# A tokenizer front that turns x on VectorE in 32x32 blocks and multiplies by the adjacency in four row tiles

## The chip, the core and the metric

The kernel runs on one core of a Trainium2 chip. The metric is device time in microseconds (us), the median of three executions. PE is the matmul engine (PEld its weight loads), DVE the vector engine, ACT the scalar engine, POOL the GpSimd engine and SP the engine that issues most DMAs; the five run their own instruction lists and wait for each other on semaphores. SBUF is the on-chip memory of 128 partitions, PSUM the memory into which PE writes, in banks of 512 float32 columns.

## The reference

The whole model has a tokenizer, one attention layer and one mixture-of-experts layer. Only the tokenizer changes here:

```python
# x: (256, 256, 207), adj: (207, 207), w1: (16, 64), w2: (64, 16), wp: (16 * 207, 512)
xg = x.reshape(b, p, s2, f).transpose(0, 1, 3, 2)          # p = 16, s2 = 16
h = jax.nn.gelu(jnp.einsum('nm,bpmd->bpnd', adj, xg) @ w1, approximate=False)
g = jnp.einsum('nm,bpnd->bpmd', adj, h) @ w2
out = g.reshape(b, p, f * s2) @ wp
```

A token is one of 256 x 16 = 4096 pairs (b, p). It has 207 nodes (m) and 16 patch positions (d). The second product by adj is folded into the weights: wfold = adj times wp over the nodes, computed once, so that out = (gelu(y @ w1) @ w2) @ wfold with y = adj times x.

## The kernel before

The tokenizer (`tokenizer_block`) has two stages.

**Front.** It computes y for all tokens and stores it to DRAM (`y_dram`), and computes wfold. It goes over 16 blocks of 256 tokens, each of 8 groups of two patch positions (DG). Per group, PE turns x (L298: 8 transposes of 128x128, 2 windows of nodes x 2 positions x 2 halves of the tokens, into `ps_xT`); ACT copies the turned x into the high part of `xT` (L434, rounding to fp32r) and DVE subtracts it for the low part (L532); PE multiplies by the adjacency (L324: for each half j of the output nodes, 128 and 80, two windows x three products high-high, high-low, low-high, 12 matmuls of 512 columns); ACT copies the first half of y out of `ps_adj` (L440), DVE the second (L540); SP stores y in quarters of a block (L178). The turn of the next group stands in PE's list ahead of the adjacency of this one. POOL issues the loads of x in halves of a block (L238) and of wp (L248). In the first 8 blocks there are two folds per block (L333: 4 matmuls in full float32, each of two passes, which the trace counts as 8). Their result is split into a high part (ACT, L448) and a low part (DVE, L546), and both are stored to `wfold_dram` (L186).

**Main.** Over 16 blocks of 256 tokens and 13 steps per block (two chunks of 128 rows of (node, position) each), the loop body being two blocks: ACT and DVE split y into high and low (L478, L598), PE expands by w1 in four row tiles of 32 rows (L376: 3 products x 4 tiles), ACT applies gelu (L487, two halves of 1024 columns), PE contracts by w2 (L386), ACT and DVE split g (L495, L604), PE projects by wfold (L401: 12 matmuls). SP loads y of each block (L191) and, at the seam, wfold in its two parts (L197), in the pieces that `LOADS` lists. The order on each engine is written out by hand: at step i PE does expand(i + 2), contract(i + 1), project(i).

Attention and experts follow; nothing of them changes.

Of the kernel before, what the change touches and what calls it, by code (L numbers as in the profile page):

```python
# [32 lines left out]
DG = 2  # L33
GROUPS = PATCH // DG
HALF = GROUPS // 2
FOLD_BLOCKS = BLOCKS // 2
PAIR = 2 * TB
STEPS = CHUNKS // 2
WINDOWS = 2

# [28 lines left out]
def tokenizer_block(nc, x, adj, wp, w1, w2, wfold_dram, y_dram, h_dram, ident, stats):  # L69


    x_tok = x.rearrange("b (p s) f -> (b p) s f", s=PATCH)
    wp_rows = wp.rearrange("(m e) n -> m e n", e=PATCH)
    wfold_rows = wfold_dram.rearrange("r (m e) n -> r m e n", e=PATCH)
    h_rows = h_dram.rearrange("(b s p) n -> b p s n", p=P, s=SUBS)
    y_rows = y_dram.rearrange("b n s t -> b (n s) t").rearrange("b (c p) t -> b p c t", p=P)

    LOADS = ((0, 6), (6, 14), (14, 20), (20, CHUNKS))
    FIRST = LOADS[0][1]
    QUADS4 = 4  # L80
    ALL = BLOCKS * STEPS

    with ExitStack() as ctx:
# [13 lines left out]
        y_turned = sb("y_turned", [P, CHUNKS, TB])  # L97
        y_split = sb("y_split", [P, 2, PARTS, PAIR], F32R)
        hidden = sb("hidden", [P, 2, QUADS4, PAIR])
        g_sb = sb("g_sb", [P, 2, PARTS, PAIR], F32R)  # L100
        h_out = sb("h_out", [P, 2, SUBS, D])
        wfold_a = sb("wfold_a", [P, PARTS, FIRST, D], F32R)

        with ExitStack() as front:
            x_in = sb("x_in", [P, 2, SUBS, 2 * HALF, NODES], of=front)
            xT = sb("xT", [P, 2, PARTS, WINDOWS, PAIR], F32R, of=front)
            y_out = sb("y_out", [P, 2, 2, 2, DG, TB], of=front)
            wfold_out = sb("wfold_out", [P, 2, 2, PARTS, D], F32R, of=front)
            wp_in = sb("wp_in", [P, 2, WINDOWS, D], of=front)
            adjT = sb("adjT", [P, PARTS, WINDOWS, NPAD], F32R, of=front)  # L110
            adj_rows = sb("adj_rows", [P, 2, NODES], of=front)
            adj_fold = sb("adj_fold", [P, WINDOWS, NPAD], of=front)
            ps_xT = psum("ps_xT", [P, 2, WINDOWS, BANK], of=front)
            ps_adj = psum("ps_adj", [P, 2, 2, BANK], of=front)
        wfold_b = sb("wfold_b", [P, PARTS, CHUNKS - FIRST, D], F32R)
        ps_hid = psum("ps_hid", [P, QUADS4, BANK])
        ps_g = psum("ps_g", [P, 2, BANK])
        ps_h = psum("ps_h", [P, SUBS, BANK])

        adj_loaded = sem("adj_loaded")  # L120
        fold_cleared = sem("fold_cleared")
        fold_adj_loaded = sem("fold_adj_loaded")
        adj_fold_ready = sem("adj_fold_ready")
        ident_ready = sem("ident_ready")
        cleared = sem("cleared")
        small_loaded = sem("small_loaded")
        adj_turned = sem("adj_turned")
        adjT_copied = sem("adjT_copied")
        adjT_whole = sem("adjT_whole")
# [5 lines left out]
        adj_done = sem("adj_done")  # L135
        y_copied = [sem(f"y_copied{j}") for j in range(2)]
        y_stored = [sem(f"y_stored{s}") for s in range(2)]
        wp_loaded = [sem(f"wp_loaded{s}") for s in range(2)]
        fold_done = sem("fold_done")
        fold_high = sem("fold_high")  # L140
        fold_copied = sem("fold_copied")
        fold_stored = [sem(f"fold_stored{s}") for s in range(2)]

        wfold_loaded = [sem(f"wfold_loaded{s}") for s in range(len(LOADS))]
        y_loaded = [sem(f"y_loaded{s}") for s in range(len(LOADS))]
# [11 lines left out]

        PLAIN = tuple(("group", dg) for dg in range(GROUPS))
        MIXED = PLAIN[:HALF] + (("fold", 0),) + PLAIN[HALF:] + (("fold", 1),)

        def uses(with_fold):
            return MIXED if with_fold else PLAIN

# [5 lines left out]

        with nc.Block() as block:  # L170
            @block.sync
            def _(sp):
                def store_y_quarter(b, n):

                    sp.wait_ge(y_copied[0], GROUPS * b + 2 * n + 2)
                    sp.wait_ge(y_copied[1], GROUPS * b + 2 * n + 2)
# [5 lines left out]
                def store_fold(b, i):  # L182
                    sp.wait_ge(fold_copied, 4 * b + 2 * i + 2)
                    for j, (n0, nn) in enumerate(NODE_SPLIT):
                        for r in range(PARTS):
                            sp.dma_start(wfold_rows[r, n0:n0 + nn, bass.ds(2 * b + i, 1), :].squeeze(1),  # L186
                                         high(wfold_out[0:nn, i, j, r])).then_inc(fold_stored[i], 16)
# [1555 lines left out]
```

## Time and profile before

| | us |
|---|---|
| median of 3 runs | 2511.67 (2510.98 to 2512.27) |
| the profiled execution | 2513.7 |
| its span, first to last instruction | 2512.2 |
| PE busy | 2357.2 (94%) |
| ACT busy | 1221.1 (49%) |
| DVE busy | 1113.9 (44%) |
| DMA moved | 308.34 MB |

The front fills the first 545 us or so, main the time to about 1577 us. Busy times are sums over instructions of the profiled execution; a matmul's end is modelled, so that matmuls that follow each other overlap in the timeline, and the distance between two starts tells what one costs. In the timeline, instructions of one line that follow each other are merged into one row with their count.

### The profile page before, as it was taken

How to read it: one execution, taken by the hardware profiler on the slowest of the kernel's cores; microseconds unless marked ns; L12 is line 12 of the kernel's file. 1: busy time of each engine (PE TensorE's matmuls, PEld its weight loads, DVE VectorE, ACT ScalarE, POOL GpSimd, SP SyncE). 2: the span in 40 equal slices, each digit the busy share in tenths (PEclk: the TensorE clock that was granted, in tenths of full speed). 3: DMA queues.
4: the chain of work that ended last, by engine and by line, in shares of the span. 5: the costliest groups of instructions: out<-in, count | busy, mean ns of one | idle time of the engine just before them, and what ended most of it. 6: DMA issues, size and time to landing. Idle time of an engine off the chain costs nothing. (4 is left out here: it accounts for less than half of the span.)

```text
span 2512.2 us, 36906 instructions
## 1 busy us (share of the span) xinstructions
PE 2357.2 (94%) x13286; PEld 1584.5 (63%) x13286; DVE 1113.9 (44%) x1916; ACT 1221.1 (49%) x1882; POOL 278.0 (11%) x279
## 2 busy tenths in 40 slices
PE   8999999989999999999999999598999774999998
PEld 6676777755555555555555555366666443888886
DVE  4555555532222222222222222367776743555553
ACT  3444444446665655566565665222222122666664
POOL 2111000000000000000000000201000001444442
PEclk9999999989999999999999999799999886999999
DMA  7777766684122111121122110400000033667664
GB/s 244 271 259 272 240 238 241 219 293 163 64 64 64 64 64 56 63 63 61 54 63 64 63 64 9 181 17 17 17 17 34 17 151 126 168 189 200 178 188 88
DMA packets 147329, 308.34 MB, mean 123 GB/s; under 512 B 10277, under 2 KB 64152, under 8 KB 147224
## 3 DMA queue, kind: packets, MB, share of 16 engines
q1 hardware_dynamic: 118296, 202.06, 24.1%
q0 software_dynamic: 28928, 104.72, 13.9%
q8 instruction: 85, 1.39, 0.2%
q14 instruction: 20, 0.16, 0.0%
HBM read 196.64 MB, written 110.10 MB: 122 GB/s over the span
## 5 line engine op out<-in xcount | busy, mean ns | idle before, releaser
L487 ACT ACTIVATE hidden<-ps_hid 128x1024 f32<-128x1024 f32 x416 | 403.7, 1022 | 381.2 <-PE ps_hid L376 381.2
L401 PE MATMUL ps_h<-wfold_b,g_sb 128*128 128x512 f32 x1920 | 484.6, 401 | 0.0
L401 PEld LDWEIGHTS ps_h<-wfold_b,g_sb 128*128 128x128 f32 x1920 | 347.9, 188 | 202.9 <-issue 133.3
L604 DVE TENSOR_TENSOR g_sb<-ps_g,g_sb 128x512 fp32r<-128x512 f32 x208 | 143.9, 692 | 712.9 <-ACT g_sb L495 712.9
L324 PE MATMUL ps_adj<-xT,adjT 128*128 128x512 f32 (+1 forms) x1536 | 389.9, 403 | 6.2 <-DVE xT L532 6.2
L324 PEld LDWEIGHTS ps_adj<-xT,adjT 128*128 128x128 f32 (+1 forms) x1536 | 250.3, 170 | 89.4 <-DVE xT L532 6.4
L386 PE MATMUL ps_g<-hidden,w2pair 128*32 128x512 f32 x1664 | 226.0, 616 | 0.0
L376 PE MATMUL ps_hid<-y_split,w1t 32*128 32x512 f32 x2496 | 202.6, 427 | 13.2 <-issue 9.3
L434 ACT CAST xT<-ps_xT 128x512 fp32r<-128x512 f32 x256 | 137.8, 590 | 143.4 <-PE ps_xT L298 143.4
L1543 PE MATMUL ps_hid<-pickedT,w_sb 128*128 128x512 f32 x768 | 191.6, 399 | 1.6 <-DVE pickedT L1652 1.6
L532 DVE TENSOR_TENSOR xT<-ps_xT,xT 128x512 fp32r<-128x512 f32 x256 | 164.9, 685 | 41.1 <-ACT xT L434 41.1
L1557 PE MATMUL ps_out<-w_sb,hiddenT 128*128 128x512 f32 x768 | 179.5, 392 | 0.1
L540 DVE COPY y_out<-ps_adj 80x512 f32<-80x512 f32 x128 | 87.9, 687 | 178.1 <-PE ps_adj L324 168.7
L376 PEld LDWEIGHTS ps_hid<-y_split,w1t 32*128 32x128 f32 x2496 | 104.7, 184 | 96.1 <-issue 72.4
L1557 PEld LDWEIGHTS ps_out<-w_sb,hiddenT 128*128 128x128 f32 x768 | 142.0, 188 | 31.5 <-DVE hiddenT L1646 2.7
L1543 PEld LDWEIGHTS ps_hid<-pickedT,w_sb 128*128 128x128 f32 x768 | 142.1, 190 | 30.5 <-issue 2.0
L401 PE MATMUL ps_h<-wfold_a,g_sb 128*128 128x512 f32 x576 | 148.2, 406 | 0.0
L401 PEld LDWEIGHTS ps_h<-wfold_a,g_sb 128*128 128x128 f32 x576 | 106.4, 192 | 65.1 <-issue 43.6
L598 DVE TENSOR_TENSOR y_split<-y_turned,y_split 128x512 fp32r<-128x512 f32 x208 | 141.6, 681 | 3.0 <-ACT y_split L478 3.0
L298 PEld LDWEIGHTS ps_xT<-ident,x_in 128*128 128x128 f32 x1024 | 121.3, 142 | 32.0 <-issue 9.0
L298 PE MATMUL ps_xT<-ident,x_in 128*128 128x128 f32 x1024 | 134.2, 275 | 3.7 <-DMA x_in<-in_x 3.7
L478 ACT CAST y_split<-y_turned 128x512 fp32r<-128x512 f32 x208 | 133.6, 643 | 0.0
(145 smaller groups left out, 2429.5 us busy)
## 6 DMA issues: line engine op xcount, KB each, us to landing
x_in<-in_x POOLq DMA_DIRECT2D x64, 828.0 KB, 8.7
y_turned<-y_dram SPq DMA_DIRECT2D x48, 768.0 KB, 4.6
y_dram<-y_out SPq DMA_DIRECT2D x64, 512.0 KB, 3.4
w_in<-in_L_ffn_w SPq DMA_DIRECT2D x32, 1024.0 KB, 6.4
y_dram<-y_out SPq DMA_DIRECT2D x64, 320.0 KB, 4.2
y_turned<-y_dram SPq DMA_DIRECT2D x16, 1024.0 KB, 5.4
wp_in<-in_L_tok_wp POOLq DMA_DIRECT2D x32, 256.0 KB, 3.9
wfold_dram<-wfold_out SPq DMA_DIRECT2D x32, 256.0 KB, 3.9
```

The lines of the kernel that those rows point to most:

```text
L298: last = nc.tensor.transpose(ps_xT[:, dg % 2, c, e * TB + s * P:e * TB + (s + 1) * P], x_in[:, dg // HALF, s, DG * (dg % HALF) + e, M_STAR ...
L324: last = nc.tensor.matmul(ps_adj[0:nn, at % 2, j, :], adjT[:, a, c, n0:n0 + nn], xT[:, dg % 2, v, c, :], start=(n == 0), stop=(n == len(te ...
L376: last = nc.tensor.matmul(ps_hid[:, q, :], w1t[rows, a, :], y_split[rows, u, v, :], start=(n == 0), stop=(n == len(PRODUCTS) - 1))
L386: last = nc.tensor.matmul(ps_g[32 * q:32 * q + 32, u, :], w2pair[:], hidden[:, u, q, :], start=True, stop=True)
L401: last = nc.tensor.matmul(ps_h[:, s, :], g_sb[:, u, a, cols], wfold_at(v, 2 * n + c), start=(n == 0 and c == 0 and m == 0), stop=(n == STE ...
L434: nc.scalar.copy(xT[:, dg % 2, PART_HIGH, c, :], ps_xT[:, dg % 2, c, :]).then_inc(x_high, 1)
L487: nc.scalar.activation(hidden[:, i % 2, 2 * half:2 * half + 2, :], ps_hid[:, 2 * half:2 * half + 2, :], ACT.Gelu).then_inc(gelu_done, 1)
L532: nc.vector.tensor_tensor(xT[:, dg % 2, PART_LOW, c, :], ps_xT[:, dg % 2, c, :], high(xT[:, dg % 2, PART_HIGH, c, :]), ALU.subtract).then_ ...
L598: nc.vector.tensor_tensor(y_split[:, i % 2, PART_LOW, :], y_turned[:, 2 * k:2 * k + 2, :].rearrange("p c t -> p (c t)"), high(y_split[:, i ...
L604: nc.vector.tensor_tensor(g_sb[:, i % 2, PART_LOW, :], ps_g[:, i % 2, :], high(g_sb[:, i % 2, PART_HIGH, :]), ALU.subtract).then_inc(g_low, 1)
L1543: last = nc.tensor.matmul(ps_hid[:, m % 2, :], w1_sb[:, u, a, k, m * P:(m + 1) * P], xT[:, u, v, k, :], start=(n == 0), stop=(n == len(ter ...
L1557: last = nc.tensor.matmul(ps_out[:, j % 2, :], hiddenT[:, a, k, j * P:(j + 1) * P], w2_sb[:, u, v, k, :], start=(n == 0), stop=(n == len(t ...
```

## The change

The front works on 32 tiles of 128 tokens with all 16 positions (2048 columns, in four quarters of 32 tokens) instead of blocks of 256 tokens.

- **Turning x.** DVE does it, by a transpose that turns each 32x32 block in place (32 tokens x 32 nodes), from `x_in` into `raw`, in SBUF. Six chunks of 32 nodes and a last one of 16 nodes that is turned twice over into the 32 rows (`x_turn`, in three groups of chunks, `NODE_GROUPS`). The tokens of quarter q stand on the partitions 32 q to 32 q + 31, and so do the nodes of its turned chunks. ACT copies `raw` to the high part of `xs` and DVE subtracts for the low part, per group.
- **Adjacency.** `adjT` is laid out with each chunk's 32 rows repeated on the four groups of partitions. `fill_group` multiplies, for each half j of the output nodes, each chunk and each product, four matmuls of 32 rows by 512 columns, one per quarter, into four banks: 3 products for 6 chunks; for the last chunk, whose 32 rows hold adj's high part on one 16 and its low part on the other, 2 products. `ps_y` is all eight banks, four for each half.
- **Copies.** ACT alone copies y out of PSUM (two copies of 1024 columns per half); the store of a half of a tile is one DMA with runs of 8 KB. x is one DMA per tile with runs of 13 KB.
- **Fold.** One fold in each of the 16 pairs of tiles, between the second and third group of the second half of the first tile, into two banks of the first half. Its result is copied by ACT and stored once in float32 (`wfold_dram` loses its two parts). In main, ACT and DVE split wfold after loading, for the first four chunks ahead of main's steps and then two chunks per step of the first block.
- **Main.** y loads come in twice as many DMAs with runs of 512 B in place of 1024 B, since `y_dram` is now by tiles of 128 tokens; `LOADS` starts with 8 chunks in place of 6.
- **adjT's preparation** is longer: DVE repeats adj's columns, PE turns 14 pieces, ACT and DVE split them and mix the last chunk.

The core of the diff:

```diff
+XTILES = TOK // P
+ROW = PATCH * NODES
 PAIR = 2 * TB
 STEPS = CHUNKS // 2
 WINDOWS = 2
+RT = 32
+NQ = P // RT
+NB = 7
+LAST = NB - 1
+LAST_M = LAST * RT
+NODE_GROUPS = ((0, 2), (2, 4), (4, NB))
+NG = len(NODE_GROUPS)
 PARTS = 2
...
+                def front_pair(pair, first=False):
+                    if not first:
+                        store_y(2 * pair - 1, 1, 1)
+                    store_y(2 * pair, 0, 0)
+                    store_fold(pair)
+                    store_y(2 * pair, 0, 1)
+                    store_y(2 * pair + 1, 1, 0)
...
+                    front_pair(pair)
                 for n in range(len(LOADS)):
                     load_y(0, n)
+                sp.wait_ge(fold_stored, 32 * PATCH)
+                sp.wait_ge(x_low, NG * XTILES)
                 load_wfold(0)
+                store_y(XTILES - 1, 1, 1)
+                sp.wait_ge(x_used, NG * XTILES)
                 for n in range(1, len(LOADS)):
                     load_wfold(n)
+                for u in range(2):
+                    for j in range(2):
+                        sp.wait_ge(y_stored[u][j], 16 * PAIRS)
...
+                def load_x_next(t, u):
+                    pool.wait_ge(x_turned, NG * (t - 2) + NG)
+                    load_x(t, u)
...
+                with pool.Fori(1, PAIRS) as pair:
+                    load_x_next(2 * pair, 0)
+                    pool.wait_ge(fold_done, 2 * pair)
+                    load_wp(pair)
+                    load_x_next(2 * pair + 1, 1)
...
-                def turn(b, dg, first=False):
-                    if dg % HALF == 0:
-                        pe.wait_ge(x_loaded[dg // HALF], 32 * b + 32)
-                    for c in range(WINDOWS):
-                        if not (first and dg < 2):
-                            pe.wait_ge(x_low, WINDOWS * (GROUPS * b + dg - 2) + c + 1)
-                        for e in range(DG):
-                            for s in range(SUBS):
-                                last = nc.tensor.transpose(
-                                    ps_xT[:, dg % 2, c, e * TB + s * P:e * TB + (s + 1) * P],
-                                    x_in[:, dg // HALF, s, DG * (dg % HALF) + e, M_START[c]:M_START[c] + P], ident[:])
-                        last.then_inc(x_turned, 1)
...
+                def fill_group(t, u, j, g):
+                    n0, nn = NODE_SPLIT[j]
+                    lo, hi = NODE_GROUPS[g]
+                    if j == 0:
+                        pe.wait_ge(x_low, NG * t + g + 1)
+                    for c in range(lo, hi):
+                        products = PRODUCTS if c < LAST else ((PART_HIGH, PART_HIGH), (PART_LOW, PART_LOW))
+                        for n, (a, v) in enumerate(products):
+                            for q in range(NQ):
+                                rows = slice(RT * q, RT * q + RT)
+                                last = nc.tensor.matmul(ps_y[0:nn, j, q, :], adjT[rows, a, c, n0:n0 + nn],
+                                                        xs[rows, u, v, c, :], start=(c == 0 and n == 0),
+                                                        stop=(c == LAST and n == len(products) - 1))
+                    if j == 1:
+                        last.then_inc(x_used, 1)
+                    elif g == NG - 1:
+                        last.then_inc(first_done, 1)
...
+                def front_tile(t, pair, u, first=False):
+                    if not first:
+                        pe.wait_ge(y_copied[0], 2 * t)
+                    if u == 1:
+                        pe.wait_ge(fold_copied, 2 * pair + 2)
+                    for g in range(NG):
+                        fill_group(t, u, 0, g)
+                    if not first:
+                        pe.wait_ge(y_copied[1], 2 * t)
+                    for g in range(NG):
+                        if u == 0 and g == NG - 1:
+                            pe.wait_ge(y_copied[0], 2 * t + 2)
+                            fold(pair)
+                        fill_group(t, u, 1, g)
+                pe.wait_ge(ident_ready, 2)
+                pe.wait_ge(adj_ready, 4)
...
+                def x_high_part(t, u, g, first=False):
+                    lo, hi = NODE_GROUPS[g]
+                    act.wait_ge(x_turned, NG * t + g + 1)
+                    if not first:
+                        act.wait_ge(x_used, NG * (t - 2) + g + 1)
+                    nc.scalar.copy(xs[:, u, PART_HIGH, lo:hi, :], raw[:, lo:hi, :]).then_inc(x_high, 1)
+                def copy_y(t, pair, u, j, first=False):
+                    n0, nn = NODE_SPLIT[j]
+                    if not first:
+                        act.wait_ge(y_stored[u][j], 16 * pair)
+                    if j == 0:
+                        act.wait_ge(first_done, t + 1)
+                    else:
+                        act.wait_ge(x_used, NG * t + NG)
+                    to = y_out[0:nn, u, j].rearrange("p d (q t) -> p q d t", q=NQ)
+                    for half in range(2):
+                        qs = slice(2 * half, 2 * half + 2)
+                        nc.scalar.copy(to[:, qs], ps_y[0:nn, j, qs, :].rearrange("p q (d t) -> p q d t", t=RT)
+                                       ).then_inc(y_copied[j], 1)
+                def copy_fold(i, first=False):
+                    if not first:
+                        act.wait_ge(fold_stored, 32 * i)
                     for j, (n0, nn) in enumerate(NODE_SPLIT):
...
+                def front_pair(pair, first=False, second=False, ahead=True):
+                    t = 2 * pair
+                    x_high_part(t + 1, 1, 0, first)
+                    if not first:
+                        copy_y(t - 1, pair - 1, 1, 1, first=second)
+                    x_high_part(t + 1, 1, 1, first)
+                    copy_y(t, pair, 0, 0, first)
+                    x_high_part(t + 1, 1, 2, first)
+                    copy_fold(pair, first)
+                    if ahead:
+                        x_high_part(t + 2, 0, 0)
+                    copy_y(t, pair, 0, 1, first)
+                    if ahead:
+                        x_high_part(t + 2, 0, 1)
+                    copy_y(t + 1, pair, 1, 0, first)
+                    if ahead:
+                        x_high_part(t + 2, 0, 2)
+                for k in range(NQ):
+                    act.wait_ge(adj_turned, k + 1)
+                    cs = slice(2 * k, min(2 * k + 2, NB))
+                    nc.scalar.copy(adjT[:, PART_HIGH, cs, :].rearrange("p c n -> p (c n)"),
+                                   ps_y[:, 1, k, 0:(cs.stop - cs.start) * NPAD]).then_inc(adj_high, 1)
+                for g in range(NG):
+                    x_high_part(0, 0, g, first=True)
+                front_pair(0, first=True)
+                front_pair(1, second=True)
...
+                def split_wfold(k):
+                    if k in [lo for lo, _ in LOADS]:
+                        act.wait_ge(wfold_loaded[part_of(k)], 16)
+                    nc.scalar.copy(wfold_at(PART_HIGH, k), high(wfold_at(PART_LOW, k))).then_inc(wfold_high, 1)
...
+                def x_turn(t, pair, u, g, first=False):
+                    lo, hi = NODE_GROUPS[g]
+                    if g == 0:
+                        dve.wait_ge(x_loaded[u], 16 * pair + 16)
+                    if not first:
+                        dve.wait_ge(x_low, NG * (t - 1) + g + 1)
+                    n = min(hi, LAST) - lo
+                    last = nc.vector.transpose(
+                        raw[:, lo:lo + n, :].rearrange("p c (d t) -> p d c t", t=RT),
+                        x_in[:, u, lo * RT:lo * RT + ROW].rearrange("p (d m) -> p d m", m=NODES)[:, :, 0:n * RT]
+                        .rearrange("p d (c m) -> p d c m", m=RT))
+                    if hi == NB:
+                        last = nc.vector.transpose(
+                            raw[:, LAST, :].rearrange("p (d a t) -> p d a t", a=2, t=RT // 2),
+                            x_in[:, u, LAST_M:LAST_M + ROW].rearrange("p (d m) -> p d m", m=NODES)[:, :, 0:RT // 2]
+                            .unsqueeze(2).broadcast_to([P, PATCH, 2, RT // 2]))
+                    last.then_inc(x_turned, 1)
+                def x_low_part(t, u, g):
+                    lo, hi = NODE_GROUPS[g]
+                    dve.wait_ge(x_high, NG * t + g + 1)
+                    nc.vector.tensor_tensor(xs[:, u, PART_LOW, lo:hi, :], raw[:, lo:hi, :],
+                                            high(xs[:, u, PART_HIGH, lo:hi, :]), ALU.subtract).then_inc(x_low, 1)
+                def front_pair(pair, first=False, ahead=True):
+                    t = 2 * pair
+                    for u in range(2):
+                        for g in range(NG):
+                            if g < NG - 1:
+                                x_turn(t + u, pair, u, g + 1, first=(first and u == 0))
+                            elif u == 0:
+                                x_turn(t + 1, pair, 1, 0)
+                            elif ahead:
+                                x_turn(t + 2, pair + 1, 0, 0)
+                            x_low_part(t + u, u, g)
+                nc.vector.memset(adj_rows[:], 0.0).then_inc(cleared, 1)
+                nc.vector.memset(adj_fold[:], 0.0).then_inc(cleared, 1)
+                nc.vector.memset(x_in[:, :, ROW:], 0.0).then_inc(cleared, 1)
+                dve.wait_ge(adj_loaded, 32)
+                for j, (n0, nn) in enumerate(NODE_SPLIT):
```

## Rows read from the trace of the kernel before

**Rows 1.** The page, part 2: busy tenths and GB/s in 40 slices
```profile
PE   8999999989999999999999999598999774999998
...
GB/s 244 271 259 272 240 238 241 219 293 163 64 64 64 64 64 56 63 63 61 54 63 64 63 64 9 181 17 17 17 17 34 17 151 126 168 189 200 178 188 88
```

**Rows 2.** Stages: us, busy us of each engine (instructions), clock, DMA share, GB/s
```profile
120.00:200.00 80.00, 80.00 (x389) 55.92 (x388) 40.56 (x62) 34.01 (x62) 9.69 (x18) 1.00 0.78 268
400.00:500.00 100.00, 100.00 (x547) 77.74 (x546) 54.55 (x83) 45.38 (x84) 7.39 (x14) 1.00 0.68 238
...
186.50:197.00 10.50, 10.50 (x49) 6.84 (x48) 4.82 (x9) 4.28 (x8) 1.62 (x4) 1.00 0.92 323
560.00:580.00 20.00, 20.00 (x140) 11.48 (x136) 5.16 (x8) 11.77 (x17) 0.00 (x0) 1.00 1.05 406
1734.50:1833.20 98.70, 90.99 (x481) 64.23 (x481) 71.85 (x143) 26.15 (x46) 9.08 (x2) 1.00 0.06 21
937.00:1066.70 129.70, 127.83 (x832) 74.12 (x832) 37.31 (x59) 77.52 (x106) 0.96 (x2) 0.99 0.19 62
```

**Rows 3.** Timeline of PE, one group: start us, us, line, operation, tiles, count
```profile
399.57 3.05 PE L324 MATMUL ps_adj<-xT,adjT 128*128 128x512 f32 x12
402.46 1.04 PE L298 MATMUL ps_xT<-ident,x_in 128*128 128x128 f32 x8
403.26 1.19 PE L324 MATMUL ps_adj<-xT,adjT 128*128 128x512 f32 x4
```

**Rows 4.** Timeline of PE, one fold and the turns behind it
```profile
83.54 3.60 PE L333 MATMUL ps_adj<-wp_in,adj_fold 128*128 128x512 f32 x8
86.97 1.04 PE L298 MATMUL ps_xT<-ident,x_in 128*128 128x128 f32 x8
```

**Rows 5.** Timeline of PE, the first adjacency matmuls
```profile
14.88 3.46 PE L324 MATMUL ps_adj<-xT,adjT 128*128 128x512 f32 x11
```

**Rows 6.** Timeline of PE, end of the front and first project step
```profile
537.67 7.80 PE L324 MATMUL ps_adj<-xT,adjT 128*128 128x512 f32 x24 [6.18 <-DVE xT L532]
...
556.46 3.04 PE L401 MATMUL ps_h<-wfold_a,g_sb 128*128 128x512 f32 x12
```

**Rows 7.** Timeline of PE in main: an expand, from its second and from its third quad
```profile
700.23 0.97 PE L376 MATMUL ps_hid<-y_split,w1t 32*128 32x512 f32 x12
...
700.57 0.63 PE L376 MATMUL ps_hid<-y_split,w1t 32*128 32x512 f32 x8
...
700.80 0.40 PE L376 MATMUL ps_hid<-y_split,w1t 32*128 32x512 f32 x4
```

**Rows 8.** Lines by form, ACT: count, busy us, mean ns, idle us before
```profile
L487 ACT ACTIVATE hidden<-ps_hid 128x1024 f32<-128x1024 f32 x416 | 403.7, 1022 | 381.2 <-PE ps_hid L376 381.2
L478 ACT CAST y_split<-y_turned 128x512 fp32r<-128x512 f32 x208 | 133.6, 643 | 0.0
L440 ACT COPY y_out<-ps_adj 128x512 f32<-128x512 f32 x128 | 75.1, 587 | 110.7 <-PE ps_adj L324 100.4 <-DMA y_dram<-y_out 10.3
```

**Rows 9.** Lines by form, DVE
```profile
L598 DVE TENSOR_TENSOR y_split<-y_turned,y_split 128x512 fp32r<-128x512 f32 x208 | 141.6, 681 | 3.0 <-ACT y_split L478 3.0
L1031 DVE TENSOR_SCALAR hn<-h,mean_var,rstd 128x512 f32 x24 | 11.5, 541 | 0.0
L1080 DVE RECIPROCAL k_inv<-k_inv 128x64 f32<-128x64 f32 x8 | 4.4, 553 | 0.3
L1148 DVE TENSOR_TENSOR w_out<-scores,w_out 128x2048 fp32r<-128x2048 f32 x1 | 2.3, 2282 | 0.0
```

**Rows 10.** DMA issues: count, KB each, median us to landing
```profile
x_in<-in_x POOLq DMA_DIRECT2D x64, 828.0 KB, 8.7
```

**Rows 11.** SPq's waits from 650 to 950 us: total us, times, longest
```profile
SPq L191 <- DVE y_split L598: 271.0, 18, 20.6
```

**Rows 12.** Timeline of PE at the end of a turn of two loops
```profile
808.83 0.97 PE L376 MATMUL ps_hid<-y_split,w1t 32*128 32x512 f32 x12 [1.75 <-issue]
...
1734.25 3.03 PE L909 MATMUL ps_out<-w_out,oT 128*128 128x512 f32 x12 [0.55 <-DVE h L1116]
```

More of the change, by code:

```diff
@@ L328, in fold @@
-                def fold(b, i, place):
-                    pe.wait_ge(wp_loaded[i], 32 * b + 32)
-                    for j, (n0, nn) in enumerate(NODE_SPLIT):
-                        bank_free(b, place[0], j, *place[1:])
-                        for c in range(WINDOWS):
-                            last = nc.tensor.matmul(ps_adj[0:nn, place[0] % 2, j, :], adj_fold[:, c, n0:n0 + nn],
-                                                    wp_in[:, i, c, :], start=(c == 0), stop=(c == WINDOWS - 1))
-                        last.then_inc(fold_done, 1)
@@ L337, in front_block @@
-                def front_block(b, with_fold, before_fold, first=False, ahead=True):
-                    for place, (kind, n) in enumerate(uses(with_fold)):
-                        at = None if first and place < 2 else (place, with_fold, before_fold)
-                        if kind == "fold":
-                            fold(b, n, at)
-                            continue
-                        if n + 1 < GROUPS:
-                            turn(b, n + 1, first)
-                        elif ahead:
-                            turn(b + 1, 0)
-                        adjacency(b, n, at)
@@ new lines, in fold @@
+                def fold(i):
+                    pe.wait_ge(wp_loaded, 32 * i + 32)
+                    for j, (n0, nn) in enumerate(NODE_SPLIT):
+                        for c in range(WINDOWS):
+                            last = nc.tensor.matmul(ps_y[0:nn, 0, j, :], adj_fold[:, c, n0:n0 + nn],
+                                                    wp_in[:, c, :], start=(c == 0), stop=(c == WINDOWS - 1))
+                        last.then_inc(fold_done, 1)
+                def front_tile(t, pair, u, first=False):
[12 more added lines that the diff above has]
+                        fill_group(t, u, 1, g)
@@ L365, in _ @@
-                front_block(BLOCKS - 1, False, False, ahead=False)
+                front_tile(0, 0, 0, first=True)
+                front_tile(1, 0, 1)
+                with pe.Fori(1, PAIRS) as pair:
+                    for u in range(2):
+                        front_tile(2 * pair + u, pair, u)
                 def expand(step, u, first=False):
@@ L373, in expand @@
                     for n, (a, v) in enumerate(PRODUCTS):
-                        for q in range(QUADS4):
+                        for q in range(NQ):
                             rows = slice(32 * q, 32 * q + 32)
@@ L470, in y_high_part @@
+                with act.Fori(2, PAIRS - 1) as pair:
+                    front_pair(pair)
+                front_pair(PAIRS - 1, ahead=False)
                 def y_high_part(step, i, b, first=False):
@@ L624, in main_pair @@
                             g_low_part(step + 1, i + 1)
+                        if first and i < STEPS:
+                            for k in wfold_steps(i):
+                                split_wfold(k)
                         if i % STEPS == STEPS - 1:
@@ L629, in _ @@
                     y_low_part(step, step)
+                for k in range(4):
+                    split_wfold(k)
                 g_low_part(0, 0)
```

382 lines of the change are left out of this document (142 added, 240 removed).

## The prediction, made before the changed kernel was run

> **What bounds the kernel now.** I read four views in turn. The page's slices [rows 1] show a first stage of some 550 us in which PE is at 9 tenths while DMA moves about 240 to 290 GB/s, then a main stage with 64 GB/s. The stage table [rows 2] makes it exact: from 120 to 200 us and from 400 to 500 us PE is busy in every microsecond at full clock, DVE and ACT for about half. The timeline of PE [rows 3] gives the unit: one group of two patch positions is twelve adjacency matmuls (399.57 to 402.46, 2.89 us) and eight turns of x (to 403.26, 0.80 us), and the groups follow each other without a gap: 3.69 us by this row, 128 groups, 472 us. A fold costs PE 3.43 us [rows 4], sixteen of them 55 us; with one stall of 6.2 us near 531 [rows 6] that is the whole stage. So the front is bound by PE alone, and only what shortens PE's list there shortens the front. It runs from the first adjacency matmul at 14.88 us [rows 5] to the last, which ends at 545.5; the first project matmul of the main stage starts at 556.46 [rows 6]. The main stage, bound by PE too (26 steps in 129.7 us, 5.0 each, PE busy 127.8 [rows 2]), keeps its work after the first block.
>
> **What PE has left to do.** The eight turns go away. The adjacency product becomes, for each tile of 128 tokens and each of the two halves of the output nodes, 6 chunks x 3 products + 1 chunk x 2 products = 20 steps, each of four matmuls of 32 rows that run side by side. Main's expand already does such steps: its second quad starts at 700.57 and its third at 700.80 [rows 7], 0.23 us for four matmuls, weight loads included, as long as one full matmul of 512 columns. Unrounded, I take 0.232. A tile is 40 steps, 9.28 us; a pair of tiles (the new loop's body, as much x as eight groups) is 18.56. Its one fold adds 3.43 [rows 4], and changing between the full and the four-tile form costs about 0.1 at each change (the first quad starts at 700.23: 0.34 to the second, against 0.23 [rows 7]) and some 0.1 more at the entry: 22.3 us per pair, 16 pairs, against 8 x 3.69 + 3.43 = 33.0 now.
>
> **What the other engines take on, per pair.** ACT: x_high copies 7 x 512 columns per tile from SBUF. A 512 copy from SBUF takes 0.643, a 1024 activation from PSUM 1.022, a 512 copy from PSUM 0.587 [rows 8]: 0.85 ns per further column, so 1024, 1024 and 1536 cost 1.08, 1.08 and 1.51, sum 3.67. All of y (four copies of 1024) is now ACT's: 4.09. With two fold copies (1.18) the pair is 16.7 us. DVE: x_low from SBUF, 0.681 for 512 and 2.282 for 2048 [rows 9], so 1.04 ns per further column and 1.22, 1.22, 1.75 = 4.19 per tile. The 32x32 turns are 3 x 1024 + 512 columns per tile, and no row shows such an operation. From below, DVE's one-source pass over 512 columns takes 0.541; the nearest in kind is the 1.04 ns of the subtraction, which I take; from above the far row is a reciprocal, 0.553 for 64 columns, 8.6 ns each [rows 9]. At 1.04 a tile's turns are 3 x 1.22 + 0.68 = 4.34, and DVE's pair 17.1. Both engines stay under 22.3, so PE hides them. The Trainium skill (Vector Engine (DVE) Microarchitecture Reference, section 3.8, The reshape front-end and per-opcode configuration) says that the transpose sustains one element per cycle per lane; no run here shows it yet, and at 0.96 GHz it would make the same 17.1.
>
> **DMA.** A pair moves x 2 x 1.70 MB, y 2 x 1.70, wp 0.52 and the folded weights 0.43 (now stored once, not as two parts): 7.75 MB. At the best rate in the trace, 406 GB/s [rows 2], that is 19.1 us; in a mixed stretch of x loads and y stores (186.5 to 197 us, 323 GB/s at a 0.92 share) 24.0; at the 268 GB/s of the front now, when PE set the pace, 28.9 [rows 2]. Runs get longer (13 KB for x, 8 KB for y), which speaks for the better end. So DMA comes level with PE. There is also a ring: POOL's queue holds x of the odd tile behind the wait for the previous fold and two wp issues. From the fold's end: 1.3 us for the wp issues, about 9 to land x (8.7 a load of half the size, two in flight [rows 10]), 1.22 for its turn, 1.75 for the x_low behind it on DVE, for which PE's third group waits; from there 8.2 us of PE work to the next fold's end: 21.8 us with semaphores. ACT waits for y_stored ahead of each y copy, with x_high queued behind it; the store it waits for was issued two tiles before (about 23 us) and moves 1 MB, so that wait is nothing unless DMA is short. Three limits at 21.8, 22.3 and 19 to 24 don't add, but they jostle: I take **23.3 us per pair**.
>
> **Start and seam.** At the start DVE now does more before x's first turn (copies of adj four times over, fourteen turns on PE, four copies on ACT, eight small operations, each 0.3 to 0.6): I put PE's first product at 19.3, and the first tile is paced by DVE (turn and x_low in series), which costs 3.3 more: an effective start of 22.6 where it was 14.9. At the seam PE's last half tile ends 4.6 us after the j=0 half. From the latter: copy 2.3, the y store 1.06 MB 2.6, y of block 0 (3.4 MB, 8.4), 2.1 MB of wfold (5.2), 2 for landing, then on ACT four wfold copies (0.64), one gelu pair (1.94), g (0.59) and DVE's part (0.69): 26.4, so 22 after PE's end; y_turned's runs halve to 512 B, for which there is no row, so I take 25 (bounds 11, as now, and 35). The other splits of wfold cost ACT 1.29 us per step in the first block, where it idles 2.0 of 5.0 (busy 77.5 of 129.7 us for 26 steps [rows 2]): nothing, and without that cover at most 13 x 1.29 = 17. In later blocks SP issues eight y loads in place of four and the runs are half as long; SP waits 271 of 300 us there [rows 11], and a load has 13 steps of 5.0 to land, so this costs nothing; uncovered it would be the load's 8 to 16 us per block.
>
> **Sum.** First project matmul: 22.6 + 16 x 23.3 + 25 = 420.4 in place of 556.5: 136 us less. The profiled execution took 2513.7 (span 2512.2), 2.0 over the median of 2511.7; the forecast on the median's scale is **2376 us**.
>
> **Rivals.**
> (a) DMA sets the pair: at 27 us (287 GB/s) the first project moves to 479.6 and the time is 2435; at 28.9 it is 2465. For it: 0.92 to 1.0 share in mixed stretches already. Against: 400 GB/s whenever one kind runs alone.
> (b) The turn costs about 2 ns a column: DVE's pair is 7168 x 2 + 1.2 + 8.4 = 23.9 of work in strict order with ACT, so 25 to 26, 2400 to 2420.
> (c) The loop's end stalls PE. Now the main loop does: ahead of the step at 808.83 PE idles 1.75 us for issue only [rows 12]. The main loop has 832 matmuls per turn; attention's turn with 481 [rows 2] waits only for DVE at its seam (0.55) [rows 12], and the new loop has 328. So the rows speak against it. If it came, 15 turns x 1.75 would be 26 us, twice that if the clock falls to its lower level after each: 2402 to 2428. The Trainium skill (Runtime: NRT & Kernel Launch, Instruction fetch mechanics) states that a taken branch whose target isn't in a window of two 16 KiB pages stalls for the fetch; by that the new body of some 660 instructions, at the page's 256 instructions to a block, would stall at each turn; the section's 128 KiB for PE speaks the other way. The trace is with the latter: attention's body is longer than the new one and shows no issue gap.
> (d) **Slower**: the turn is a slow operation. Break-even: the first project comes at 556.5 when a pair takes (556.5 - 22.6 - 25)/16 = 31.8 us; DVE reaches that when turns cost (31.8 - 8.4 - 1.2)/7168 = 3.1 ns a column. At four cycles, 4.2 ns, the pair is 39.7 and the time 2638. It lies well inside the bounds of the rows, between 1.04 and 8.6.
> (e) The change doesn't do what it says: four row tiles don't run side by side in a long stream. At 0.93 us per step the pair is 78 us and the time over 3200. The expand rows speak against it, though they show only three steps in a row.
>
> **Chances.** The forecast's case (21.8 to 25.5 per pair, seam 11 to 30: 2345 to 2412) 0.62; (a) 0.14; (b) 0.08; (c) 0.06; (d) 0.08; (e) 0.02. The range that leaves out (d), (e) and the upper part of (a) is 2345 to 2440. A measurement of this kernel tells some 0.2% (5 us) from no change. Faster by more than that: the forecast, (a), (b) and (c) less 0.01 for worse ends of (a), 0.89; within it 0.02, with 0.01 from (d) near its break-even; slower 0.09, the rest of (d) and (e).
>
> **What would show it.** In the stage table of the changed kernel: a front of some 395 us with PE busy over 90%, DVE and ACT at about 75%, 320 to 350 GB/s. In the timeline: steps of four matmuls 0.23 apart; a turn of 1024 columns at 1.2 us (2.2 for b, 4.4 for d); idle of PE before its third group with DVE's x_low as the releaser where the ring or DMA sets the pace; no issue gap once per pair (c). The seam: about 25 us between the last adjacency matmul and the first project. The prediction is wrong if PE's idle in the front exceeds 15%, or if the granted clock falls in it: at the lower level a step takes twice as long.

## The result, and the profile after

| | before | after |
|---|---|---|
| median, us | 2511.97 (2510.98 to 2513.45) | 2391.85 (2390.65 to 2394.33) |
| the profiled execution, us | 2513.7 | 2390.97 |
| its span | 2512.2 | 2389.5 |
| first adjacency product, first project | 14.88, 556.46 | 26.93, 448.86 |

The ratio is 0.9523, with an interval of 0.9506 to 0.9539: 120 us less. The forecast was 2376, its range 2345 to 2440. In the profiled executions the first project comes 107.6 us sooner (136 were forecast), and what stands behind it takes 15.1 us less (nothing was forecast): 2512.2 - 556.46 against 2389.5 - 448.86.

The page of the changed kernel, PE's busy tenths and GB/s in 40 slices of 59.7 us, answers to [rows 1]; the last line is PE's group of adjacency matmuls (count | busy, mean ns of one | idle before and its releaser):

```profile
PE   5999999799999999999999994899899686999998
...
GB/s 225 296 327 310 296 333 258 242 67 67 67 55 65 67 57 52 66 67 67 67 67 56 64 23 154 37 18 35 18 18 18 46 131 174 184 194 183 195 183 83
...
L305 PE MATMUL ps_y<-xs,adjT 32*128 32x512 f32 (+1 forms) x5120 | 313.9, 399 | 32.5 <-DVE xs L578 32.5
```

The front ends in the eighth slice (before, in the ninth of 62.8 us), and moves some 310 GB/s in place of some 250. Its matmuls waited 32.5 us in all, 5.75 of them ahead of the first product, and always for DVE's x_low. The stage table of the changed kernel (us; busy us of PE, PEld, DVE, ACT, POOL; clock; DMA share; GB/s) answers to [rows 2]:

```profile
100.00:200.00 100.00, 92.86 (x1358) 63.36 (x1352) 64.60 (x56) 62.95 (x65) 8.61 (x16) 1.00 0.86 318
200.00:300.00 100.00, 92.84 (x1304) 63.57 (x1300) 64.84 (x56) 61.81 (x64) 8.60 (x16) 0.97 0.83 305
...
424.20:448.90 24.70, 9.04 (x61) 3.14 (x53) 5.78 (x9) 13.29 (x18) 0.00 (x0) 0.63 1.08 363
...
939.60:1066.30 126.70, 126.50 (x840) 73.61 (x832) 37.47 (x58) 77.65 (x107) 1.43 (x2) 1.00 0.21 63
```

PE is no longer busy throughout in the front: 7% of each stretch is idle. DVE and ACT are at 65% and 62%, and DMA's share is 0.83 to 0.88 between 100 and 400 us, so nothing is full. The last row is a turn of main's loop: 126.7 us with PE busy in all but 0.2, where it was 129.7 with PE idle for 1.9.

Where PE's idle time sits is seen in the timeline of one pair of tiles (start us, us, engine, line; idle before and its releaser):

```profile
211.27 3.70 PE L318 MATMUL ps_y<-wp_in,adj_fold 128*128 128x512 f32 x8
...
214.91 14.17 PE L305 MATMUL ps_y<-xs,adjT 32*80 32x512 f32 x240
...
215.63 1.13 POOL L256 DMA_DIRECT2D wp_in<-in_L_tok_wp  x2 [20.87 <-PE ps_y L318]
...
216.94 0.54 POOL L248 DMA_DIRECT2D x_in<-in_x  x1 [0.18 <-issue]
...
227.85 1.25 DVE L563 STREAM_TRANSPOSE raw<-x_in 128x1024 f32<-128x1024 f32 x1 [6.68 <-DMA x_in<-in_x]
229.02 1.72 DVE L578 TENSOR_TENSOR xs<-raw,xs 128x1536 fp32r<-128x1536 f32 x1
...
230.79 4.93 PE L305 MATMUL ps_y<-xs,adjT 32*128 32x512 f32 x80 [1.72 <-DVE xs L578]
...
235.65 3.70 PE L318 MATMUL ps_y<-wp_in,adj_fold 128*128 128x512 f32 x8
...
239.28 6.98 PE L305 MATMUL ps_y<-xs,adjT 32*80 32x512 f32 x116
```

From one fold to the next is 24.38 us here. It is a ring, that is, a chain of waits that comes back to where it began. The fold ends at 214.91; POOL, which waited 20.87 us for that, issues two loads of wp and then the x of the odd tile (216.94); DVE waits 6.68 us for that x; behind its first turn stands, in DVE's list, the x_low for which PE's third group waits; 8.49 us later the next fold ends. It is the ring that the prediction described, with a longer way round.

In the pair ahead of this one, PE's wait was followed by the lower clock. From the same kernel's timeline:

```profile
204.88 6.47 PE L305 MATMUL ps_y<-xs,adjT 32*128 32x512 f32 x80 [1.78 <-DVE xs L578]
```

The 80 matmuls that took 4.93 us above took 6.47 here; at 205.3 us the granted clock is 0.50, the level of 1.2 GHz. Of the fifteen distances from fold to fold, eleven are 23.95 to 24.81 us, and four, with such a stretch in them, 25.99 to 26.27.

### The profile page after: what moved, and what is told of

Read it like the earlier page. It is cut to its first block and busy times, and to the rows that moved or that the text cites. A ratio compares the mean times of both kernels' runs of the same rounds, so it can differ in the third digit from the quotient of the medians.

```text
span 2389.5 us, 40912 instructions
## 1 busy us (share of the span) xinstructions
PE 2194.2 (92%) x15856; PEld 1446.5 (61%) x15856; DVE 1117.3 (47%) x1755; ACT 1252.6 (52%) x1752; POOL 262.4 (11%) x247
## 5 line engine op out<-in xcount | busy, mean ns | idle before, releaser
L388 PE MATMUL ps_h<-wfold_b,g_sb 128*128 128x512 f32 x1728 | 436.1, 401 | 0.0
L388 PEld LDWEIGHTS ps_h<-wfold_b,g_sb 128*128 128x128 f32 x1728 | 313.1, 188 | 182.5 <-issue 119.9
L305 PE MATMUL ps_y<-xs,adjT 32*128 32x512 f32 (+1 forms) x5120 | 313.9, 399 | 32.5 <-DVE xs L578 32.5
L305 PEld LDWEIGHTS ps_y<-xs,adjT 32*128 32x128 f32 (+1 forms) x5120 | 233.0, 167 | 118.5 <-DVE xs L578 34.4
L388 PE MATMUL ps_h<-wfold_a,g_sb 128*128 128x512 f32 x768 | 194.9, 402 | 0.0
L388 PEld LDWEIGHTS ps_h<-wfold_a,g_sb 128*128 128x128 f32 x768 | 139.9, 189 | 82.5 <-issue 54.5
L563 DVE STREAM_TRANSPOSE raw<-x_in 128x1024 f32<-128x1024 f32 x96 | 118.7, 1237 | 100.7 <-DMA x_in<-in_x 100.7
L423 ACT CAST xs<-raw 128x1024 fp32r<-128x1024 f32 (+1 forms) x96 | 114.7, 1194 | 70.6 <-DVE raw L563 68.4
L437 ACT COPY y_out<-ps_y 80x1024 f32<-80x1024 f32 (+1 forms) x128 | 123.2, 1013 | 43.2 <-PE ps_y L305 43.1
L578 DVE TENSOR_TENSOR xs<-raw,xs 128x1024 fp32r<-128x1024 f32 (+1 forms) x96 | 132.1, 1377 | 29.0 <-ACT xs L423 28.9
```

The costliest lines, as they stand in the source:

```text
L305: last = nc.tensor.matmul(ps_y[0:nn, j, q, :], adjT[rows, a, c, n0:n0 + nn], xs[rows, u, v, c, :], start=(c == 0 and n == 0), stop=(c == L ...
L388: last = nc.tensor.matmul(ps_h[:, s, :], g_sb[:, u, a, cols], wfold_at(v, 2 * n + c), start=(n == 0 and c == 0 and m == 0), stop=(n == STE ...
L437: nc.scalar.copy(to[:, qs], ps_y[0:nn, j, qs, :].rearrange("p q (d t) -> p q d t", t=RT)).then_inc(y_copied[j], 1)
L578: nc.vector.tensor_tensor(xs[:, u, PART_LOW, lo:hi, :], raw[:, lo:hi, :], high(xs[:, u, PART_HIGH, lo:hi, :]), ALU.subtract).then_inc(x_lo ...
```

## The experiments

**1. Is the pair set by the ring, or by DMA's bandwidth?** Both theories fit 318 GB/s at a share of 0.86. The first edit asks for the odd tile's x before POOL waits for the fold; the bytes are the same. (The kernel before was measured again beside each group of experiments; its medians lie between 2509.66 and 2511.97 us, so that a difference of medians between two groups is uncertain by some 2 us.)

```diff
                     load_x_next(2 * pair, 0)
+                    load_x_next(2 * pair + 1, 1)
                     pool.wait_ge(fold_done, 2 * pair)
                     load_wp(pair)
-                    load_x_next(2 * pair + 1, 1)
```

> POOL's list in the front's loop has x of the odd tile ahead of the wait for the previous fold and of the wp loads, in place of behind them. Theory (ring): the pair of tiles takes 24.4 to 26 us because x of the odd tile is asked for only after the fold (fold's end, two wp issues, 11 us to land, one turn, one x_low, then PE). Asked for early, it is there in time: PE's wait ahead of its third group (some 2 us a pair, and the clock's lower level after some of them) goes, the pair falls to 22.3 to 22.8, PE's busy share in the front rises over 98%, and the time to about 2350 to 2365. Rival (bandwidth): 7.75 MB a pair at some 315 GB/s is what DMA can carry with these sizes; then the order of two loads moves the wait but doesn't shorten the pair: 24.4 to 24.9, 2385 to 2395.

Measured: 2355.58 us (ratio 0.9384, 0.937 to 0.9398). Its stage table and PE's timeline:

```profile
100.00:200.00 100.00, 100.00 (x1444) 69.29 (x1440) 73.42 (x63) 67.83 (x71) 10.21 (x19) 1.00 0.95 343
200.00:300.00 100.00, 100.00 (x1500) 71.47 (x1496) 72.87 (x64) 70.11 (x73) 9.14 (x17) 1.00 0.97 349
```

```profile
216.04 3.70 PE L318 MATMUL ps_y<-wp_in,adj_fold 128*128 128x512 f32 x8
219.67 18.81 PE L305 MATMUL ps_y<-xs,adjT 32*80 32x512 f32 x320
238.41 3.70 PE L318 MATMUL ps_y<-wp_in,adj_fold 128*128 128x512 f32 x8
```

The pair is 22.37 us (216.04 to 238.41), PE never stops, and DMA moves 349 GB/s. Bandwidth is refuted as the limit of the changed kernel; the ring was it, and with it gone PE is.

**2. Which part of the ring?** Here the x stays behind the wait for the fold, and only the loads of wp go behind it:

```diff
                     pool.wait_ge(fold_done, 2 * pair)
-                    load_wp(pair)
                     load_x_next(2 * pair + 1, 1)
+                    load_wp(pair)
```

> POOL still waits for the previous fold before x of the odd tile, but issues wp's two loads behind that x, not ahead. Theory (ring, and each term of it counts): x is asked for 1.1 us earlier and has 0.52 MB less ahead of it (1.3 us at 400 GB/s), so the pair falls by 1.2 to 2.4 us, to 22.4 to 23.7, and the time to 2355 to 2374. Rival (only the fold's wait counts, or the landing of x is set by the stores of y beside it): the pair stays over 24, 2380 to 2392.

Measured: 2356.11 us (0.9375 to 0.9403), as good as the first. From the timeline of this kernel:

```profile
219.99 18.81 PE L305 MATMUL ps_y<-xs,adjT 32*80 32x512 f32 x320
...
220.83 0.54 POOL L248 DMA_DIRECT2D x_in<-in_x  x1 [17.36 <-PE ps_y L318]
221.42 1.14 POOL L256 DMA_DIRECT2D wp_in<-in_L_tok_wp  x2
...
230.59 1.25 DVE L563 STREAM_TRANSPOSE raw<-x_in 128x1024 f32<-128x1024 f32 x1 [4.33 <-DMA x_in<-in_x]
```

The x is issued 0.84 us behind the fold's end in place of 2.03, and its turn starts 9.76 us behind the issue in place of 10.91. That is 2.3 us less in a ring of 24.38: 22.0, just under PE's 22.37. So to take half a megabyte of wp, with its two issues, from in front of x is enough to free PE, though the ring that is left lies less than half a microsecond below it.

**3. The start.** PE's first product came at 26.93. The timeline of the changed kernel:

```profile
1.63 0.75 POOL L248 DMA_DIRECT2D x_in<-in_x  x1 [0.86 <-POOLq L1787]
...
2.12 0.79 SPq L210 DMA_DIRECT2D adj_rows<-in_L_tok_adj  x2
...
17.08 0.56 DVE L598 COPY adj_rep<-adj_rows 128x768 f32<-128x768 f32 x1 [14.57 <-DMA adj_rows<-in_L_tok_adj]
...
26.93 1.65 PE L305 MATMUL ps_y<-xs,adjT 32*128 32x512 f32 x12 [5.75 <-DVE xs L578]
```

adj, 167 KB, lands after 15 us. The edit lets POOL wait for it before it asks for x and wp:

```diff
-                load_x(0, 0)
                 make_identity(nc, pool, ident, ident_ready)
+                pool.wait_ge(adj_loaded, 32)
+                load_x(0, 0)
                 load_wp(0)
```

> POOL waits for adj before it issues the first loads of x and wp. Theory: DVE's first copies start at 17.1 us in place of 8 because adj's two small loads, issued at 2.1, share the DMA engines with 3.4 MB of x; with x held back adj lands before 6, its preparation ends by 13, x lands by 12 to 14 and PE's first product comes at 17 to 19 in place of 26.9: 2382 to 2385. Rival: adj's loads are slow by themselves, behind DVE's clears: then the first product stays at 27 or comes later, since x is issued later, and the time is 2392 to 2400.

Measured: 2383.05 us (2380.71 to 2386.43; ratio 0.9475 to 0.9504). The timeline of this kernel:

```profile
7.40 0.56 DVE L599 COPY adj_rep<-adj_rows 128x768 f32<-128x768 f32 x1 [4.90 <-DMA adj_rows<-in_L_tok_adj]
7.69 1.00 POOL L248 DMA_DIRECT2D x_in<-in_x  x1 [5.91 <-DMA adj_rows<-in_L_tok_adj]
...
19.27 2.94 PE L306 MATMUL ps_y<-xs,adjT 32*128 32x512 f32 x24 [7.76 <-DVE xs L579]
```

Alone, adj lands 9.7 us earlier (7.40 against 17.08), though x is asked for 6 us later, and the first product comes 7.7 us earlier. The theory holds; the medians differ by 8.8 us, of which the start is 7.7 and the rest within the spread of the runs.

**4. The seam.** Between the last adjacency matmul (its end at 424.6) and the first project the changed kernel takes 24.3 us. Its timeline:

```profile
422.73 10.32 SPq L200 DMA_DIRECT2D y_turned<-y_dram  x8
...
423.73 0.86 PE L305 MATMUL ps_y<-xs,adjT 32*80 32x512 f32 x12
...
433.15 1.00 SPq L206 DMA_DIRECT2D wfold_a<-wfold_dram  x1
...
442.30 1.14 ACT L516 CAST wfold_a<-wfold_a 128x512 fp32r<-128x512 f32 x2 [5.23 <-DMA wfold_a<-wfold_dram]
...
448.86 3.31 PE L388 MATMUL ps_h<-wfold_a,g_sb 128*128 128x512 f32 x9
```

wfold's first piece stands behind eight issues of y, of which main's first step needs two. The edit moves it:

```diff
-                for n in range(len(LOADS)):
-                    load_y(0, n)
+                load_y(0, 0)
                 sp.wait_ge(fold_stored, 32 * PATCH)
                 sp.wait_ge(x_low, NG * XTILES)
                 load_wfold(0)
+                for n in range(1, len(LOADS)):
+                    load_y(0, n)
```

> At the seam SP issues the first piece of wfold right behind the first piece of y, ahead of the other six y loads. Theory: between the last product of the front (424.2) and the first project matmul (448.9) the last thing to come is wfold's first piece (442.3), which waits behind 2.4 MB of y in SP's queue: with it ahead, project starts 5 to 7 us earlier, 2384 to 2388. Rival: the y pieces pushed back are needed as soon (steps 4, 7 and 10 of the first block are 20 us and more away, so I give it little), or ACT's list sets the seam: within 2 us of the time without the edit, 2390 to 2394.

Measured: 2385.68 us (2385.01 to 2387.2; ratio 0.9491 to 0.9517). The timeline of this kernel:

```profile
419.80 6.21 PE L305 MATMUL ps_y<-xs,adjT 32*128 32x512 f32 x104
...
426.17 2.52 SPq L206 DMA_DIRECT2D wfold_a<-wfold_dram  x1
...
444.27 2.11 PE L388 MATMUL ps_h<-wfold_a,g_sb 128*128 128x512 f32 x8
```

426.0 to 444.27 is 18.3 us, 6.0 less. The medians differ by 6.2 us, but the intervals of the two ratios overlap, so the seam in the trace shows the gain and the time alone does not; in this execution the front took 1.5 us more than in the changed kernel's, and its first project comes 4.6 us earlier. Experiment 5 shows the same seam again.

**5. All three.** The edits of experiments 1, 3 and 4 in one kernel.

> The three edits together: x of the odd tile ahead of the fold's wait, adj ahead of the first x, wfold's first piece behind y's first piece. Theory (the three parts lie behind each other, so they add): 2391.9 - 36.3 - 8.8 - 6.2 = 2340.6, so 2337 to 2345, with pairs of 22.4, a first product near 19 and a seam near 18.5 us. Rival (a part is hidden behind another, as when the faster front has x or y later than now): 2346 to 2356.

Measured: 2341.98 us (2341.66 to 2343.35), ratio 0.9332 (0.9318 to 0.9345). The singles add up to 36.3 + 8.8 + 6.2 = 51.3; this is 49.9. In the profiled executions the first project comes at 398.04 in place of 448.86, with a seam of 18.2 us. Its stage table, for the whole run of adjacency matmuls:

```profile
18.90:379.40 360.50, 360.18 (x5244) 252.60 (x5248) 258.94 (x223) 243.56 (x252) 32.38 (x60) 1.00 0.92 330
```

PE is busy in 360.18 of 360.50 us at full clock: this front is PE's own work and nothing else, 22.5 us a pair. It is the fastest version measured here.

**6. Behind the first project: main's loop.** The 15.1 us there were not foreseen. PE's waits between 600 and 1400 us (total us, times, longest), first in the kernel before, then in the changed one:

```profile
PE ps_hid L376 <- issue: 9.3, 5, 2.0
```

```profile
PE ps_hid L364 <- issue: 0.2, 1, 0.2
```

The stall at the end of each turn, of which [rows 12] shows one, is gone: five of them in that stretch, 9.3 us. The clock, at 0.99 over the turn in [rows 2], is 1.00 now, and PE's busy time of a turn falls from 127.83 to 126.50: in the kernel before, the granted clock was 0.50 for a while behind four of the five stalls (at 938, 1068, 1198 and 1328 us). 9.3 + 4 x 1.33 = 14.6 us, nearly all of the 15.1. The loop's body is nearly the same instructions. A theory: where the loop lies in PE's instruction list decides, as the front ahead of it is now shorter. It was tried by instructions without effect, at the head of PE's list: waits for something long true.

```diff
+                for _ in range(150):
+                    pe.wait_ge(ident_ready, 2)
```

In the changed kernel, 150:

> 150 waits that are already met stand at the head of PE's list, where it is idle; nothing else. The main stage takes 12.6 us less in the changed kernel than before, though its steps are the same, because PE's idle of some 2 us at each end of its loop (and the lower clock after it) is gone. Theory (place): whether PE idles there hangs on where the loop's first instruction stands in the instruction stream, counted in blocks of 256, in which the trace shows 16 KB instruction loads; the pad puts it at the same place in its block as in the kernel before, so the idle comes back: five gaps of about 2 us, 2401 to 2406. Rival (length): it hangs on the loop being 8 instructions shorter than before, or on the first block's splits: no gaps, 2390 to 2394.

Measured: 2403.74 us (0.956 to 0.9587), 11.9 more, as the theory had it. From the first project to the last, main takes 9.0 us more in the profiled execution (1015.0 in place of 1006.0); the rest lies outside it. But the gaps are elsewhere. From PE's timeline of this kernel:

```profile
959.85 0.97 PE L366 MATMUL ps_hid<-y_split,w1t 32*128 32x512 f32 x12
960.75 1.05 PE L376 MATMUL ps_g<-hidden,w2pair 128*32 128x512 f32 x3
962.60 1.05 PE L376 MATMUL ps_g<-hidden,w2pair 128*32 128x512 f32 x5 [0.80 <-issue]
```

They lie inside the turn's first contract, not ahead of its first expand. The same with 106 in the kernel before:

> The kernel before, with 106 waits that are already met at the head of PE's list, where it is idle; its work is the same. Theory (place): the pad moves main's loop to the place in its block of 256 instructions that it has in the changed kernel (205 + 106 = 311 = 256 + 55, counted from the trace's instructions), so PE's idle at the ends of main's loop goes (five gaps of 2.1 to 2.4 us and the lower clock after four of them): main takes 12 us less, 2496 to 2501, against 2510 to 2512 without the pad. Rival (length): the loop is still 8 instructions longer than in the changed kernel and the gaps stay: 2509 to 2514.

Measured: 2510.84 us (ratio 0.9992 to 1.001): nothing; the five gaps are there as before, 9.3 us. The trace counted two such waits as one instruction, so it was doubled, 212 in the kernel before:

> The kernel before, with 212 waits that are already met at the head of PE's list. With 106 the trace showed 53 more instructions on PE, half of what was written, so the pad of the earlier run moved the loop only half as far as meant. Theory (place, with the pad counted as the trace shows it): 212 waits are 106 instructions, and main's loop now stands where it stands in the changed kernel: the five gaps at the loop's ends go, 2496 to 2501. Rival (something else than the loop's start, as its length of 1780 against 1772 instructions): the gaps stay at 2.1 to 2.4 us, 2508 to 2514.

Measured: 2516.07 us (ratio 1.0013 to 1.0032), with five gaps of 9.1 us in all, where they were. It is a little slower since these waits were not without effect: PE's first adjacency product comes at 18.52 in place of 14.88, and main is as long as before (1020.5 and 1020.6). And 300 in the changed kernel:

> The changed kernel with 300 waits that are already met at the head of PE's list: 150 instructions, as the trace counts them. Theory (place): main's loop stands where it stands in the kernel before, so gaps of 2.1 to 2.4 us come at its first instruction, with the lower clock after most of them: 2402 to 2408. Rival (place doesn't decide the gap at the first instruction): no gap there; 2390 to 2396, or a gap further into the loop as with the shorter pad, 2400 to 2405.

Measured: 2393.32 us (2388.94 to 2399.34), with no issue gap between 600 and 1400 us at all. So a displacement can bring gaps (the 150), but it neither took the old ones from the kernel before nor brought them into the changed one. The theory as stated falls. That the gaps vanished is shown, and about what they cost; why they did is open. Not tried: a body of main's loop with another number of instructions.

## Why the prediction came out as it did

The first project was put at 420.4 and came at 448.86, 28.5 us later. Start + 7.6, tiles + 21.6, seam - 0.7. The part behind the first project, put at no change, gave 15.1 back; 28.5 - 15.1 = 13.4 is the miss on the profiled execution. That the two errors run against each other is luck: by the front alone the time would have been some 2407 us, in the stated range but near the end of the forecast's own case. (That case is stated as 2345 to 2412; its ends, 21.8 with a seam of 11 and 25.5 with one of 30, add up to 2338 and 2416.)

- **PE's own work** was put at 22.3 us a pair, and is 22.37 in experiment 1. The row-tile steps hold for 80 in a row: 219.67 to 238.41 is 18.74 us, 0.234 each with the change of form in it, where 0.232 was taken. So (e) is out.
- **The ring** is the term that failed. It was put at 21.8 and is 24.38, and so the pair, taken at 23.3, came to (424.6 - 26.93)/16 = 24.9, the slow first tile included. Piece by piece, predicted and measured: POOL's start behind the fold, left to "semaphores", 0.72; wp's issues 1.3, and 1.31; x's landing 9, and 10.91; turn 1.22, and 1.17; x_low 1.75, and 1.77; PE's work to the next fold's end 8.2, and 8.49. The landing was taken from loads of half the size [rows 10], without the wp loads ahead of them. The mechanism and its place were named; the size was not, and the jump from three near-equal limits to 23.3 had no row behind it. In four pairs the idle time of PE was followed by the lower clock level (0.97 in the stretch from 200 to 300 us), which no term of the sum had. A granted clock that falls in the front is one of the two signs by which the forecast said it would be wrong, and it fell; the other, idle over 15%, did not come (7%). Nor did the 320 to 350 GB/s and the 75% of DVE and ACT: they are 305 to 324, 65% and 62%.
- **DMA.** The forecast called it level with PE. Experiment 1 shows 349 GB/s with PE never waiting, so (a) was no limit at this pace.
- **DVE and ACT.** From the lines by form of the changed kernel between 60 and 380 us (count, busy, mean ns, idle before):

```profile
L563 DVE STREAM_TRANSPOSE raw<-x_in 128x1024 f32<-128x1024 f32 x77 | 95.3, 1237 | 87.5 <-DMA x_in<-in_x 87.5
...
L578 DVE TENSOR_TENSOR xs<-raw,xs 128x1024 fp32r<-128x1024 f32 x52 | 62.6, 1204 | 23.5 <-ACT xs L423 23.5
L423 ACT CAST xs<-raw 128x1024 fp32r<-128x1024 f32 x52 | 54.5, 1049 | 55.2 <-DVE raw L563 55.0 <-issue 0.2
L437 ACT COPY y_out<-ps_y 80x1024 f32<-80x1024 f32 x52 | 49.9, 1010 | 6.6 <-PE ps_y L305 6.6
```

  The turn costs 1.237 where 1.22 was taken from the subtraction's rate, x_low 1.204 for 1.22, x_high 1.049 for 1.08, y's copy 1.010 for 1.02. So (b) and (d) are out. The turn of 512 columns takes 0.67, so a further column costs (1.237 - 0.67)/512 = 1.11 ns. The Trainium skill's one element per cycle (Vector Engine (DVE) Microarchitecture Reference, section 3.8, The reshape front-end and per-opcode configuration), 1.04 ns at the 0.96 GHz by which the prediction read it, agrees within 7%.
- **The loop's end**, (c): PE is busy in all of 200 us in experiment 1, over some nine turns of the new loop. No stall. The Trainium skill's window of two pages (Runtime: NRT & Kernel Launch, Instruction fetch mechanics), by which this body would stall at each turn, is spoken against by that; main's loop shows that stalls at a turn exist, and that they can come and go with an edit elsewhere.
- **The start** was put at 19.3 for PE's first product and came at 26.93. The work behind adj takes 9.85 us (17.08 to 26.93). With adj on time (experiment 3) the first product comes at 19.27, but with 1.92 us of waiting for the later x in it, so that it meets the 19.3 is in part luck. What failed is that adj's landing was not costed at all, though 3.9 MB are asked for around it.
- **The seam**, 25 for 24.3, is right in sum. The runs of 512 B, for which there was no row, cost nothing that shows, and 6 us of it were SP's order, which the prediction's sum had in it as 8.4 us of y ahead of wfold.
- **Main** was put at no change: the splits of wfold indeed cost little, about 1 us at most (first project to the loop's end at 700.45 is 251.6 us; in the kernel before, to 808.83, 252.4, of which 1.75 is the stall). That the stalls of [rows 12] would go was not foreseen.

## What to carry to other kernels

Here several engines came level, and it was not the sum of any one's work that set the pace but a ring of waits through a queue; what stands ahead of a load in its queue belongs to the ring. So look for such a ring. List for each load who waits for it first, and issue in that order: here three such moves, none of which changes any work, are worth 50 us. And cost the first load of the kernel too.

## What the runs showed of the hardware

At the start of the changed kernel, a small load beside a large one got about one packet for each of the large one's. From the DMA view of the changed kernel, 4.5 to 7 us (queue: packets, MB, share):

```profile
q0 software_dynamic: 75, 0.99, 93.4%
q1 hardware_dynamic: 69, 0.06, 6.7%
```

75 packets of x, 13.2 KB each, passed beside 69 of adj, 828 B each: adj got 6% of the bytes. The Trainium skill (DMA: Bandwidth & Descriptors, Queues, rings and completion order) says that a DMA engine takes a whole packet from each queue in turn. The nearly equal counts of this stretch agree with turns of equal size. Later they are not equal: from 10 to 13 us, with adj still to land, the same view has

```profile
q0 software_dynamic: 100, 1.28, 99.8%
q1 hardware_dynamic: 6, 0.00, 0.5%
```

Whether turns are equal there on such engines as still have packets of adj, the view does not tell; counted over all of them, equal turns do not account for adj's 15 us. That the loads of x and wp delay adj is shown (experiment 3); that the length of x's runs does was not tried by itself.

DMA carried loads and stores mixed at 349 GB/s for 100 us, a share of 0.97, without holding up PE (experiment 1); the mixed stretch of [rows 2] had shown 323.

Waits already met at the head of PE's list cost 11.9 us in one case, some 9 of it in main's loop, and nothing measurable in two others (experiment 6); a difference of 0.5% between two kernels need not come from the edit's own work.
